# New slots, fillers and transfers in the first three steps of a fused attention and feed-forward layer

## The diff under test

Steps -1, 0 and 1 get slot tables of their own (step 1 had the common one before). The maxima of step -1 begin two slots later, those of step 1 two slots earlier. In step -2 the transposed second half of the input, X1, goes to the bank ST[1] instead of waiting for GA. The layer norm of sequence 1 is computed earlier and in place. The copies RK and bkT move from ScalarE to VectorE, and ScalarE's latent weights go ahead of its copy of X0. The first keys are sent head by head, 6 transfers on each of two queues (6 on each before too, heads 0 and 1 on one and 2 and 3 on the other), and the rows of g go from SBUF to SBUF in two transfers instead of by way of DRAM. The three warm-up matmuls of 128 columns become 50 of 32 columns, which wait only for the identity, with 6 more behind the turned query weights and 3 behind the key weights. Of the clipping, the two halves of W2 move from VectorE to GpSimd.

```diff
-FIRST_A = {-1: {0: "G1", 1: "V", 3: "X0", 5: "X1", 8: "K", 14: "G0", 26: "R"},
-           0: {1: "G1", 6: "V", 9: "X0", 11: "X1", 14: "K", 18: "G0", 29: "R"}}
+FIRST_A = {-1: {0: "G1", 4: "X0", 5: "X1", 8: "V", 9: "K", 20: "G0", 25: "R"},
+           0: {1: "G1", 8: "V", 12: "X0", 14: "X1", 15: "K", 18: "G0", 26: "R"},
+           1: {1: "G1", 6: "V", 8: "X0", 10: "X1", 13: "K", 17: "G0", 26: "R"}}
...
-FIRST_S = {-1: {"ln a": 1, "ln b": 1}, 0: {"ln a": 7, "ln b": 8}}
-
-FIRST_MX = {-1: 0, 0: 4, 1: 2}
...
+FIRST_MX = {-1: 2, 0: 4, 1: 0}
...
-        SCALE_AT, CLIP_AT, TURN_AT = 20, 28, 4
-        WARM = 3
+        SCALE_AT, CLIP_AT, TURN_AT = 18, 24, 6
+        WARM = (50, 6, 3, 3)
...
+        def x_bank(st, task):
+
+            return ST[1] if st.s == -2 and task == "X1" else GA
...
+                for j, k in ((0, 1), (1, 0), (1, 1), (1, 2), (3, 0), (3, 1)):
+                    sp.dma_start(KS[0][k * DC:(k + 1) * DC, j, :].bitcast(F32),
+                                 gst[0][j * DC:(j + 1) * DC, k % 2, :].bitcast(F32)).then_inc(k_first[j], 16)
+
+            def first_rows():
+
+                sp.wait_ge(mask_done[0], 1)
+                for a in range(2):
+                    sp.dma_start(KS[0][3 * DC + a:3 * DC + a + 1, 0:G, :].bitcast(F32),
+                                 grow[DC:DC + G, a, :].bitcast(F32)).then_inc(k_first[0], 16)
...
+            def clip():
+
+                pool.wait_ge(scale_done, 2)
+                for w in w2n:
+                    g.tensor_scalar(w, w, grec[:, 1:2], -1.0, ALU.mult, ALU.max).then_inc(clip_done[1], 1)
+                for i, w in enumerate(w2n):
+                    pool.wait_ge(clip_done[1], i + 1)
+                    g.tensor_scalar(w, w, 1.0, MAGIC, ALU.min, ALU.add).then_inc(clip_done[1], 1)
...
+                for j, k in ((0, 0), (0, 2), (2, 0), (2, 1), (2, 2), (3, 2)) if p == gr == 0 else last_two:
...
+                dve.wait_ge(qk_turned, 1)
...
+                        dve.wait_ge(nm_done[0], 1)
+                        dve.wait_ge(x1_in, 16)
+                        ln_stats(x2[0], 0, 1, range(NT), True)
...
+            def keep_busy(times):
+
+                for i in range(times):
+                    mm(GF[:, 0:DC], ident[:, :], ident[:, 0:DC], start=True, stop=True)
+
             def query_weights():
+                pe.wait_ge(cst, 2)
+                keep_busy(WARM[0])
                 pe.wait_ge(cst, 6)
-
-                for i in range(WARM):
-                    mm(GF[:, 0:P], ident[:, :], ident[:, :], start=True, stop=True)
                 pe.wait_ge(w_qk, 16 * N_QK)
```

More of the change, by code:

```diff
@@ L41 @@
 G_AT = {"battn": 0, "pow": 0, "H7": 8, "pow2": 12, "b2": 17, "H3": 31}
-FIRST_A = {-1: {0: "G1", 1: "V", 3: "X0", 5: "X1", 8: "K", 14: "G0", 26: "R"},
-           0: {1: "G1", 6: "V", 9: "X0", 11: "X1", 14: "K", 18: "G0", 29: "R"}}
-FIRST_V = {-1: {"G1": (0, 1), "K": (9, 1), "G0": (15, 0)},
-           0: {"G1": (1, 1), "ln stats a": (4, 0), "ln stats b": (4, 1), "K": (15, 1), "G0": (19, 0), "LT0": (21, 0), "rec0": (22, 0),
-               "back0": (22, 1), "un0": (24, 0)}}
-FIRST_S = {-1: {"ln a": 1, "ln b": 1}, 0: {"ln a": 7, "ln b": 8}}
-FIRST_MX = {-1: 0, 0: 4, 1: 2}
+FIRST_A = {-1: {0: "G1", 4: "X0", 5: "X1", 8: "V", 9: "K", 20: "G0", 25: "R"},
+           0: {1: "G1", 8: "V", 12: "X0", 14: "X1", 15: "K", 18: "G0", 26: "R"},
+           1: {1: "G1", 6: "V", 8: "X0", 10: "X1", 13: "K", 17: "G0", 26: "R"}}
+FIRST_V = {-1: {"G1": (1, 0), "K": (10, 0), "G0": (21, 0)},
[8 rows of a table added]
+FIRST_S = {-1: {"ln a": 4, "ln b": 4},
+           0: {"ln a": 8, "ln b": 10},
+           1: {"ln a": 4, "ln b": 5}}
+FIRST_MX = {-1: 2, 0: 4, 1: 0}
 BY_ACT = (3, 7)
@@ L254, in layer_kernel @@
         scale_done = sem("scale_done")
-        clip_done = sem("clip_done")
+        clip_done = [sem(f"clip_done{i}") for i in range(2)]
         turn_full = sem("turn_full")
@@ L466, in step @@
                     sp.wait_ge(ga_free, a_index(st, "G1") + 1)
+                    if s == -1:
+                        sp.wait_ge(g_sent, 16)
                     key_rows(p, 1)
@@ L473, in step @@
                     wait(sp, ks_in[1], read)
-                    sp.dma_start(gscr[st.par].rearrange("a h s -> h a s"), grow[DC:DC + H, :, :].bitcast(F32)).then_inc(g_sent, 16)
+                    if s == -2:
+                        first_rows()
+                    if s > -2:
+                        sp.dma_start(gscr[st.par].rearrange("a h s -> h a s"), grow[DC:DC + H, :, :].bitcast(F32)).then_inc(g_sent, 16)
                     if -2 < s < NB - 3:
@@ L485, in step @@
                         first_keys()
+                        sp.dma_start(gscr[0].rearrange("a h s -> h a s"), grow[DC:DC + H, :, :].bitcast(F32)).then_inc(g_sent, 16)
                     else:
@@ L496, in step @@
                     if s == 0:
-                        sp.wait_ge(xln_done, 2)
+                        sp.wait_ge(ga_free, a_index(before(st), "X1") + 1)
                     if s == 1:
@@ L537, in norm @@
             def norm(which, b):
+                if which == 0 and b == 1:
+                    pool.wait_ge(xln_done, 1)
                 pool.wait_ge(mv_done[which], b + 1)
@@ L550, in step @@
                 for n in range(SLOTS):
+                    if s == -1 and n == 16:
+                        clip()
                     if st.out and n == G_AT["battn"]:
@@ L592, in key_weights @@
                     at(bkc[j * DC:(j + 1) * DC, :], b.rearrange("(c a) -> c a", a=1))
[L594 to L597, removed]
             def latent_weights():
@@ L639, in step @@
                 s = st.s
-                if s == -2:
-                    query_weights()
                 for n in range(SLOTS):
@@ L666, in step @@
                         if n == at + S_LATE.get(task, 0) and st.has_a(task):
+                            if s == -2 and task == "X0":
+                                latent_weights()
                             act_a_task(st, task, a_index(st, task))
                             if s == -2:
-                                if task == "X0":
-                                    latent_weights()
                                 if task == "G0":
@@ L691, in normalize @@
                 src = x2[0] if s == -1 else xln
-                if s == -1:
-                    act.wait_ge(g_sent, 16)
                 for t in (2 * i, 2 * i + 1):
-                    last = a.activation(xln[:, t, :], src[:, t, :], ACT.Identity, bias=nmr[:, 0, t:t + 1],
+                    last = a.activation(src[:, t, :], src[:, t, :], ACT.Identity, bias=nmr[:, 0, t:t + 1],
                                         scale=rstd[:, 0, t:t + 1])
@@ L704, in first_keys @@
                 act.wait_ge(ga_free, a_index(st, task) + 1)
[L705 to L708, removed]
+                last_two = [(j, k) for j in range(2, G) for k in range(3)]
+                for j, k in ((0, 0), (0, 2), (2, 0), (2, 1), (2, 2), (3, 2)) if p == gr == 0 else last_two:
+                    act.dma_start(KS[p][k * DC:(k + 1) * DC, gr * G + j, :].bitcast(F32),
+                                  gst[gr][j * DC:(j + 1) * DC, k % 2, :].bitcast(F32)).then_inc(arrived(j), 16)
             def act_a_task(st, task, n):
@@ L713, in act_a_task @@
                 if task[0] == "X":
-                    a.activation(xT[:, int(task[1]), :], GA[:, :], ACT.Copy).then_inc(ga_free, 1)
+                    a.activation(xT[:, int(task[1]), :], x_bank(st, task)[:, :], ACT.Copy).then_inc(ga_free, 1)
                 elif task == "K":
@@ L743, in act_a_task @@
                             for j in range(G):
-                                act.wait_ge(k_first[j], (3 + (j == 0)) * 16)
+                                act.wait_ge(k_first[j], (3 + 2 * (j == 0)) * 16)
                     a.activation(gst[gr][:, 0, :], (U if s == -2 else GA)[:, :], ACT.Identity, bias=bG[:, gr:gr + 1]).then_inc(gh_done, 1)
@@ L776, in query_weights @@
                 dve.wait_ge(qk_turned, 1)
+                v.tensor_copy(RK, tk)
+                v.tensor_copy(bkT, tb[1]).then_inc(rk_done, 1)
                 v.tensor_copy(LQ[:, :, 0:DC], tq)
@@ L817, in clip @@
                 dve.wait_ge(scale_done, 2)
[L818 to L825, removed]
+                v.tensor_scalar(w1n, w1n, grec[:, 0:1], -1.0, ALU.mult, ALU.max).then_inc(clip_done[0], 1)
+                dve.wait_ge(clip_done[0], 1)
+                v.tensor_scalar(w1n, w1n, 1.0, MAGIC, ALU.min, ALU.add).then_inc(clip_done[0], 1)
             def inner_weights(n):
@@ L881, in dve_task @@
                             output_weights(0)
-                            dve.wait_ge(x1_in, 16)
-                            ln_stats(x2[0], 0, 1, range(NT), True)
                 elif task in ("ln stats a", "ln stats b"):
@@ L994, in query_weights @@
                 last.then_inc(qr_turned, 1)
+                keep_busy(WARM[1])
             def latent_weights():
@@ L1020, in key_weights @@
                 last.then_inc(wg_full, 1)
```

(10 more changed lines are left out.)

## The computation

```python
x = x + attn(layernorm(x))      # x: 16 x 512 x 256
x = x + ffn(layernorm(x))
# attn: latent attention, 8 heads, latent width 32, rotary part 32
c_q, c_kv = h @ W_DQ + b_DQ, h @ W_DKV + b_DKV
q = concat(c_q @ W_UQ + b_UQ, c_q @ W_QR + b_QR)     # per head 128 + 32
k = concat(c_kv @ W_UK + b_UK, h @ W_KR + b_KR)      # the second part shared by the heads
o = softmax(q @ k.T / sqrt(160)) @ (c_kv @ W_UV + b_UV)
attn = o @ W_O + b_O
# ffn: both weights rounded to -1, 0, 1
q(W) = clip(round(W / (mean(abs(W)) + 1e-5)), -1, 1)
ffn = relu(x @ q(W1).T + b1) @ q(W2).T + b2          # width 1024
```

## Where the time went without the edit

| | |
|---|---|
| median of 3 runs | 879.75 us (879.61 to 880.54) |
| the profiled execution | 879.54 us, span 877.7 us |
| PE busy | 839.5 us (96%) |
| DVE busy | 708.9 us (81%) |
| POOL busy | 648.7 us (74%) |
| ACT busy | 506.4 us (58%) |
| chain that ended last | PE 86%, DVE 7%, ACT 3%, POOL 2% |

### Its profile

The page is one execution under the profiler, slowest core; times in us unless marked ns, Lnnn a source line. Parts: engine busy times, 40 slices in busy tenths (PEclk is TensorE's granted clock), DMA queues, the critical chain, the costliest instruction groups (busy, mean ns, idle before and its releaser), DMA issues.

```text
span 877.7 us, 13891 instructions
## 1 busy us (share of the span) xinstructions
PE 839.5 (96%) x4774; PEld 573.2 (65%) x4774; DVE 708.9 (81%) x1356; ACT 506.4 (58%) x921; POOL 648.7 (74%) x597
## 2 busy tenths in 40 slices
PE   6777998999999999999999999999999999999998
PEld 4444454666777767666777767666677767665667
DVE  4797467979898898979898898979798898875455
ACT  4546546665756565655756565655757556546521
POOL 2006666978887896978887887978887887879962
PEclk9769879999999999999999999999999999999999
DMA  7331312213131313222131413223121313101101
GB/s 228 85 79 31 87 46 64 69 51 83 31 105 47 111 47 85 72 57 80 42 95 42 112 47 91 67 59 86 51 83 38 110 46 86 47 19 31 46 16 37
DMA packets 51063, 59.39 MB, mean 68 GB/s; under 512 B 9553, under 2 KB 36497, under 8 KB 50929
## 3 DMA queue, kind: packets, MB, share of 16 engines
q1 hardware_dynamic: 49456, 57.62, 24.3%
q10 hardware_dynamic: 1536, 0.89, 0.5%
HBM read 21.25 MB, written 8.91 MB: 34 GB/s over the span
## 4 chain that ended last, share of the span: by engine, by line
PE 86%; DVE 7%; ACT 3%; POOL 2%; issue 1%; DMA 1%; SPq 0%; ACTq 0%; POOLq 0%
PE bST L1105 14%; PE bMX L1126 13%; PE bU L1089 13%; PE bL L1080 4%; PE bGA L1162 3%; DVE shift L855 3%; PE bU L1193 3%; PE bGF L1220 3%; PE bL L1206 3%; PE bGF L1193 3%; PE bGF L1217 3%; PE bL L1209 3%; PE bGF L1206 2%; PE bGF L1209 2%; PE bGA L1157 2%; PE bU L1217 2%
## 5 line engine op out<-in xcount | busy, mean ns | idle before, releaser
L653 ACT ACTIVATE E<-bST 128x512 f32<-128x512 f32 x512 | 289.0, 595 | 293.0 <-PE bST L1105 291.4
L855 DVE TENSOR_REDUCE shift<-bMX 128x1 fp32r<-128x512 f32 x496 | 329.8, 682 | 55.8 <-PE bMX L1126 52.2
L569 POOL TENSOR_TENSOR esum<-esum,E 128x512 f32<-128x512 f32 x256 | 321.9, 1288 | 14.3 <-ACT E L653 13.9
L569 POOL TENSOR_TENSOR esum<-E 128x512 f32<-128x512 f32 x128 | 161.7, 1293 | 91.6 <-ACT E L653 91.6
L1105 PE MATMUL bST<-CQS,KS 106*128 106x512 f32 x512 | 219.8, 435 | 3.1 <-ACT E L653 2.3
L1126 PE MATMUL bMX<-KS,CQX 98*128 98x512 f32 x496 | 215.1, 439 | 6.0 <-DVE shift L855 4.7
L1105 PEld LDWEIGHTS bST<-CQS,KS 106*128 106x128 f32 x512 | 97.5, 191 | 79.5 <-issue 42.0
L1126 PEld LDWEIGHTS bMX<-KS,CQX 98*128 98x128 f32 x496 | 96.1, 195 | 41.7 <-DVE shift L855 25.6
L1089 PE MATMUL bU<-E,V 128*32 128x512 f32 x1024 | 119.2, 606 | 0.0
L540 POOL TENSOR_TENSOR vareps<-mv,epsc 128x4 f32<-128x4 f32 x32 | 6.6, 207 | 98.6 <-DVE mv L845 98.6
L1089 PEld LDWEIGHTS bU<-E,V 128*32 128x32 f32 x1024 | 30.3, 111 | 70.6 <-issue 58.9
(11 more groups left out here) (236 smaller groups left out, 1518.2 us busy)
## 6 DMA issues: line engine op xcount, KB each, us to landing
KS<-gst SPq DMA_DIRECT2D x372, 64.0 KB, 2.3
x<-in_L_attn_h_t SPq DMA_DIRECT2D x17, 512.0 KB, 3.9
out<-w1nat SPq DMA_DIRECT2D x64, 128.0 KB, 1.8
xg<-in_L_attn_h_t SPq DMA_DIRECT2D x15, 512.0 KB, 4.1
CQS<-CQX SPq DMA_DIRECT2D x16, 192.0 KB, 2.5
E<-in_L_attn_W_O SPq DMA_DIRECT2D x1, 1024.0 KB
w1nat<-in_L_ffn_W SPq DMA_DIRECT2D x1, 1024.0 KB, 9.6
KS<-gst ACTq DMA_DIRECT2D x12, 64.0 KB, 2.1
```

What stands on the lines that cost most here:

```text
L569: g.tensor_tensor(esum[:, j, :], first, E[:, (q + kt) % NE, j, :], ALU.add).then_inc(es_done, 1)
L653: a.activation(E[:, q % NE, j, :], ST[n % 2][:, :], ACT.Exp, scale=SCALE).then_inc(e_done, 1)
L855: v.reduce_max(shift[b % 2][:, m % NT, KM + m // NT:KM + m // NT + 1], mx_bank(b, m)[0][:, :], AX.X).then_inc(mx_done, 1)
```

## Expected

TensorE is fully busy from the third step, so only preparation and first steps count: preparation about nothing, keys and g 2 us, clipping about 1.5, slots 4 to 5; about 8 us off 879.75 gives 872, range 864 to 882.

## On the chip

Slower: a run takes 0.73% more time than it did.

The changed kernel takes 886.07 us (median of 4 runs, 884.59 to 886.52) beside 879.76 us before (879.61 to 880.54): a ratio of 1.0073, with a 95% interval of 1.0054 to 1.0092. It is slower by 6.3 us.

The account below looks back on a forecast made before the run.

Parts of the forecast that it names:

- The step that failed: Weight preparation: fillers bring the high clock after a few microseconds, end near 14 us; the chain behind regains about 6.5 us.
- where the forecast had nothing: Preparation up to the projections: late fillers, faster matmuls, X1's separate bank and earlier copies together change about nothing.
- The strongest other side: Weight preparation: fillers stay at 0.255 us per instruction, weights turned some 19 us later, near 890 us; chance of slower 0.23.
- the gain of 8 us set against it: Keys and rows of g, clipping, and new slots in steps 0 and 1: about 8 us off in sum.
- Where the fillers' price comes from: Weight preparation: each filler is two instructions loading 128 weight columns for 32 data columns, 0.255 us per instruction.
- The gain of 2 us from sending the first keys and the rows of g in another way: Behind the preparation: g no longer goes through DRAM and keys use two queues by head, 2 us off.
- The gain in steps 0 and 1: Steps 0 and 1: new slots recover 4 to 5 us of TensorE idle time; clipping moved off VectorE counts about 1.5 us.

## Review

### Why the prediction was wrong

The prediction was 872 us with a range of 864 to 882 and a chance of 0.70 for faster; the kernel took 886.07 us beside 879.76 and was slower.

**The main cause: the fillers, matmuls on the identity that only keep TensorE busy, cost 19.5 us where they stand in front of and within the weight preparation, and the rest of the change gains 12.5 us.** With the fillers alone put into the old kernel the time was 898.37 us beside 878.86 for the old kernel in the same series; with the changed kernel's fillers left out it was 866.31 us. The two add up to plus 7.0, and 6.3 was measured. The 50 fillers are 100 instructions and held TensorE from 1.52 to 23.05 us, so that the query weights, which land at 7.6 us, were turned at 22.99. The few behind them (2.77 and 1.49 us) were on the chain of waits as well.

- *The step that failed: the forecast rested on the condition that the fillers bring TensorE's high clock after a few microseconds.* The prediction priced a filler instruction at 0.255 us at the low clock from a similar group of weight loads and took half of that for most of them, so that they would end near 14 us, and the chain behind them would run at double speed and win the delay back. The price at the low clock was about right, 0.215 us. But it stayed there to the hundredth instruction, and the projection behind them, four instructions of 512 columns, still took 3.76 us, where it takes 1.72 at the high clock. The Trainium skill ("TensorE: Matmul & The Clock Gate", section "Part 1: The HAM clock gate") says that sustained activity brings TensorE from 1.2 to 2.4 GHz. For these fillers the trace does not agree: TensorE was busy for 21.5 us in a row and stayed at the low level, so a busy row of the profile is not that activity by itself.
- *With the clock the preparation would still not have come out even.* With 128 columns of data instead of 32 in the same number of fillers the clock did rise: the 100 took 13.98 us, the projection 1.96 us, and the kernel 873.51 us. That is near the forecast of 872, but for other reasons: these fillers still cost 7.2 us against none, where the forecast had nothing, and what balances this is a gain of 12.5 us from the rest, where it had 8. The clock had fallen again when the next sequence was projected (3.41 us, against 1.73 without fillers).
- *The strongest other side was named*: fillers at the low price throughout, near 890 us, with a chance of 0.23 for slower. This is what came, 4 us lower: its delay of 19 us was right (19.5), and the gain of 8 us set against it was too small.
- *Where the fillers' price comes from was right.* With 32 columns of weights in place of 128 the 100 took 5.50 us and the kernel 866.66 us. The Trainium skill (the same page, section "LDWEIGHTS (loading the stationary operand)") says that a load takes time by its columns. The trace agrees in proportion: in the first 1.5 us of fillers 28 instructions with 32 columns ran, where 7 with 128 did.
- *The gain of 2 us from sending the first keys and the rows of g in another way was too large.* Transfers were not what bound there. Before, TensorE waited only 0.53 us for them; the rest of the time it had work of its own in front. And VectorE began its copy of keys and the reductions of the maxima at 29.75 us with the fillers left out, against 29.94 before: the copy now comes first, and it waits for ScalarE, which issues six transfers before (4.10 us). All of the preparation and step -1 together gained 1.3 us.
- *The gain in steps 0 and 1 was right in kind and too small.* The prediction gave 4 to 5 us to the new slots and 1.5 us to the clipping. The kernel works in steps of one sequence each, of which -2 and -1 fill the pipeline. From the end of step -1 to the same point of step 2 the kernel before needs 150.50 us and the changed one with its fillers left out 140.29, so 10.2 us; with fillers of 32 columns of weights, in an execution whose clock fell less in step 1, it was 137.68, so 12.8 us. In the first of the two TensorE's idle time fell by 5.4 us, about what the prediction had counted, and its busy time by 4.8 us for the same 663 matmuls, at a granted clock of 0.93 instead of 0.91. This second part the prediction left out. Most of the gain lies in step 0, 38.04 us instead of 47.85. How it divides between slots and clipping was not tried.

### What to carry to other kernels

An instruction that is there only to keep an engine warm is in program order like any other: compare its whole length, the weight load included (21.54 us here), with the time at which the first real operand lands (7.6 us). Judge whether it warms the engine by the duration of a known matmul behind it, not by the engine's busy share. And when a change has several parts, a good result downstream can hide a loss in front: here one line kept a gain of 12.5 us from showing.

### What the hardware showed beyond expectation

- TensorE, busy without a gap from 1.52 to 23.05 us with fillers of 128 weight columns and 32 data columns, stayed at the low level; with 128 data columns it rose within the fillers' run, and with 32 of each it was high right behind them.
- The level gained by fillers was soon lost: behind fillers with 32 columns of each the first transposes took 1.15 us instead of 1.91, but the projection 7 us later was back at 3.75 us, with a granted clock of 0.50 from 11 to 13 us.
- On GpSimd a clipping operation on 128x1024 took 3.71 us, on VectorE 0.75 us. None of the four clipping operations on GpSimd stands on the chain of waits all the same; GpSimd was idle for 37.14 us before them.
